# A sign moved ahead of two silus on ScalarE, and a gate product moved ahead of the weight sums on VectorE

**Trace summary.** The page is one execution under the profiler, slowest core; times in us unless marked ns, Lnnn a source line. Parts: engine busy times, 40 slices in busy tenths (PEclk is TensorE's granted clock), DMA queues, the critical chain, the costliest instruction groups (busy, mean ns, idle before and its releaser), DMA issues.

```text
span 6939.3 us, 85879 instructions; the slowest of 8 cores (6885.3 to 6939.3 us)
## 1 busy us (share of the span) xinstructions
PE 5836.0 (84%) x25970; PEld 2589.4 (37%) x26057; DVE 4560.7 (66%) x5790; ACT 2495.6 (36%) x3160; POOL 386.0 (6%) x262
## 2 busy tenths in 40 slices
PE   2129999888888889996988994099999999988999
PEld 0014433333333334442433441044444444433444
DVE  3747777888888777647775544955555555577743
ACT  5666664545454100106655642033333333300000
POOL 0000001333333100000000000000000000000000
PEclk6569999999999999997999997599999999999999
DMA  9987876787778768754687465022222222276935
GB/s 322 330 299 271 286 272 201 216 226 228 221 222 225 212 192 254 217 158 125 193 258 227 152 187 171 6 83 89 88 86 88 88 88 87 99 226 180 266 113 131
DMA packets 446291, 1280.90 MB, mean 185 GB/s; under 512 B 41024, under 2 KB 131472, under 8 KB 376208
## 3 DMA queue, kind: packets, MB, share of 16 engines
q1 hardware_dynamic: 239152, 865.34, 40.0%
q10 hardware_dynamic: 206688, 410.06, 19.7%
HBM read 983.74 MB, written 291.50 MB: 184 GB/s over the span
## 4 chain that ended last, share of the span: by engine, by line
PE 50%; DVE 21%; DMA 16%; issue 7%; ACT 5%; ACTq 1%; DVEq 1%; SPq 0%
PE pb L598 27%; PE pb L671 13%; PE pb L725 9%; DMA wraw<-wgu 4%; DMA gst<-g1d 3%; ACT sgn L1461 2%; DVE ta L957 2%; DMA adn<-wst 2%; DVE tb L957 2%; DMA wst<-wo 2%; DVE gst L1123 2%; DMA x1d<-otmp 1%; DVE gmax L995 1%; DVE u L1011 1%; DMA xs<-x_cT 1%
## 5 line engine op out<-in xcount | busy, mean ns | idle before, releaser
L671 PE MATMUL pb<-qb,aring 128*128 128x512 f16 x6144 | 1353.7, 383 | 81.3 <-DVE qb L1144 39.3
L598 PE MATMUL pb<-blk,sx 128*128 128x512 f16 x6144 | 1388.6, 379 | 36.5 <-DVE u L1047 24.1
L598 PE MATMUL pb<-blk,ta 128*128 128x512 f16 x4096 | 986.5, 397 | 158.4 <-DVE c L1056 157.6
L598 PE MATMUL pb<-blk,tb 128*128 128x512 f16 x4096 | 925.8, 379 | 1.4 <-ACT u L1543 1.3
L671 PEld LDWEIGHTS pb<-qb,aring 128*128 128x128 fp8e4 x6144 | 603.9, 98 | 831.3 <-issue 126.0
L598 PEld LDWEIGHTS pb<-blk,sx 128*128 128x128 f16 x6144 | 598.5, 98 | 769.5 <-issue 53.7
L598 PEld LDWEIGHTS pb<-blk,ta 128*128 128x128 f16 x4096 | 410.5, 101 | 701.9 <-issue 268.8
L598 PEld LDWEIGHTS pb<-blk,tb 128*128 128x128 f16 x4096 | 400.5, 98 | 485.6 <-issue 3.7
L995 DVE TENSOR_TENSOR gmax<-pb,gmax 128x512 f32<-128x512 f32 x512 | 354.3, 692 | 331.1 <-ACT pb L1500 292.9
L1531 ACT ACTIVATE c<-pb 128x512 f32<-128x512 f32 x256 | 150.1, 595 | 1036.1 <-PE pb L598 1036.1
L1123 DVE TENSOR_TENSOR gst<-gst,q2t 128x512 f32<-128x512 f32 x512 | 350.9, 685 | 67.1 <-DMA gst<-g1d 66.3
(11 more groups left out here) (202 smaller groups left out, 6578.1 us busy)
## 6 DMA issues: line engine op xcount, KB each, us to landing
raw<-wgu SPq DMA_DIRECT2D x128, 1024.0 KB, 8.3
raw<-wdn SPq DMA_DIRECT2D x128, 1024.0 KB, 6.8
gst<-g1d SPq DMA_DIRECT2D x512, 256.0 KB, 5.4
aring<-adn SPq DMA_DIRECT2D x224, 512.0 KB, 5.3
wraw<-wgu ACTq DMA_DIRECT2D x64, 1024.0 KB, 11.0
wraw<-wgu SPq DMA_DIRECT2D x64, 1024.0 KB, 10.6
g1d<-c ACTq DMA_DIRECT2D x256, 256.0 KB, 2.5
g1d<-u ACTq DMA_DIRECT2D x256, 256.0 KB, 2.7
```

Of the source, the lines that this page charges most:

```text
L598: m = e.matmul(out=pb[bank + p][:], lhsT=w[:, i * 128:(i + 1) * 128], rhs=BLK(i, b, p), start=start and i == 0, stop=stop and i == 7, skip ...
L671: m = e.matmul(out=pb[c][:], lhsT=ARING(n)[:, k * 128:(k + 1) * 128], rhs=QB(p, role, k), start=(k == 0), stop=(k == 31))
```

**Starting point.**

| what | value |
|---|---|
| time, median of 3 runs | 6923.96 us (6918.15 to 7085.11) |
| the profiled execution's own time | 6940.84 us |
| its span, slowest core | 6939.3 us |
| TensorE, busy | 5836.0 us (84%) |
| VectorE, busy | 4560.7 us (66%) |
| ScalarE, busy | 2495.6 us (36%) |
| GpSimd, busy | 386.0 us (6%) |
| TensorE waiting ahead of the `ta` matmuls of L598 | 158.4 us, 157.6 of it for VectorE's L1056 |
| mean of one of these matmuls | 397 ns (379 ns for those with `tb` and `sx`) |

**Task.**

```python
def bitlinear(x, w):          # activations rounded to -128..127, weights to -1, 0, 1
    return jnp.einsum('btc,oc->bto', _quant_act(x), _quant_weight(w))
h = bitlinear(x, w_gate_up)   # w_gate_up: (16384, 2048)
a, b = jnp.split(h, 2, axis=-1)
h = jax.nn.silu(a) * b
return bitlinear(h, w_down)   # w_down: (2048, 8192)

x = x + 0.5 * ffn(layernorm(x))
x = x + attention(layernorm(x))
x = x + 0.5 * ffn(layernorm(x))
```

**Change tried.** On VectorE the two `g1` products of a pass now come before the three sums of the next pass's blocks (`sums(j + 1)`) and after the ternary step of its second row, in both gate-up stages. On ScalarE, in the first stage, the sign of the next pass's second row comes before the two `silu1` activations instead of after them.

```diff
@@ vector_program, gu
                         e.tensor_tensor(out=U3(p), in0=pb[2 + p][:], in1=U3(p), op=ALU.add).then_inc(
                             S["dve"], tick("dve", st, "c22", j, p))
-                    if j + 1 < NJ:
-                        if first:
-                            ternary(j + 1, 1)
-                        sums(j + 1)
+                    if first and j + 1 < NJ:
+                        ternary(j + 1, 1)
                     for p in range(2):
                         e.wait_ge(S["pe"], at("pe", st, "M4", j, p))
                         e.wait_ge(S["act"], at("act", st, "silu1", j, p))
                         e.tensor_tensor(out=C1(j, p), in0=C1(j, p), in1=pb[p][:], op=ALU.mult).then_inc(
                             S["dve"], tick("dve", st, "g1", j, p))
+                    if j + 1 < NJ:
+                        sums(j + 1)
@@ scalar_program, gu
                         e.activation(out=U3(p), in_=pb[p][:], func=AF.Copy).then_inc(
                             S["act"], tick("act", st, "u3", j, p))
+                    if first and j + 1 < NJ:
+                        sign(j + 1, 1)
                     for p in range(2):
                         e.wait_ge(S["dve"], at("dve", st, "phi1", j, p))
                         e.activation(out=C1(j, p), in_=C1(j, p), func=AF.Silu).then_inc(
...
                     if first:
                         if j + 1 < NJ:
                             row_store(j + 1, 0, "tern", j + 1, 0)
-                            sign(j + 1, 1)
                         if j > 0:
                             unit_stores(j - 1)
```

**Predicted.** The prediction took TensorE to bound the second stage and expected VectorE to become the limit in the first stage's late passes. Gains of 50 us late and 33 us early gave 6924 - 83 = 6841 us, between 6775 and 6895 us.

**After the run.** The edit saved 1.0% of the run time.

The kernel after takes 0.9898 of the time before, with a 95% interval of 0.987 to 0.9927: 6847.86 and 6849.37 us in the executions that this goes by, against 6914.71 to 6923.96 us before, so faster by 1.0%, inside 2%.

The account below looks back on a forecast made before the run.

Parts of the forecast that it names:

- the second gate-up stage: Second gate-up stage: TensorE busy for a whole 900 us stretch, VectorE for 516 us, so the change gains nothing there.
- the gate product: First gate-up stage, late part: the product TensorE waits for, behind a ternary step and three sums; starts some 4 us earlier.
- the late passes: Late part of the first gate-up stage: 1.2 us a pass gained for 41 passes, 50 us.
- TensorE's gap: First stage, late part: TensorE waits 52.8 us before the first product, 3.1 us a pass, for the gate product.
- wait for the sign: First stage, late part: a ternary step waits 30.6 us, nearly all for its sign, 1.8 us a pass, which the change removes.
- the store's wait: First stage, late part: VectorE's ternary of down weights waits 13.4 us for a store, expected to take back part of 1.8 us.
- the early passes: Early part of the first gate-up stage: 1.5 us a pass gained for 22 passes, 33 us.
- wait for raw down weights: First stage, early part: ScalarE waits for these weights; TensorE's wait for a copy comes from this and will stay.
- `ta` matmuls: First stage, late part: TensorE's matmuls before the first product average 431 ns against 379 ns, another 1.7 us a pass.
- The rival: First stage: the sign waits for its weights, holding silus and gate product by 1 us a pass, 6985 us; chance 0.02.

**Why the prediction was right.**

**The stage without the change's effect.** The prediction said that the second gate-up stage would gain nothing, since TensorE was busy throughout. It took 1527.3 us before and 1526.6 us after, each on the kernel's slowest core.

**The place of the gain.** It said that the sign would fit into the time in which ScalarE waited for the second silu, and that the gate product would come some 4 us earlier. In one late pass of each kernel it starts 7.3 us after the start of `M3` before and 2.8 us after, and TensorE's wait for it, 157.6 us over the kernel before, has gone.

**The main cause of what was measured** is that the late passes of the first stage (23 to 63) are bound by VectorE's work and waits, and that TensorE's gap costs time only as far as it lengthens these. The change took away VectorE's waits for the signs, and a wait of VectorE for a store, which the change does not move, took half of that back. In 1000 us of that part VectorE's three waits before were 57.0 us for the second row's sign, 17.9 us for the first row's sign and 36.8 us for the store of the down weights, 111.7 us or 3.3 us in each of 34 passes. After, the signs' waits are gone and the store's is 75.8 us, 2.2 us in each of 35 passes. The difference, 1.1 us, is the 1.01 us by which a late pass became shorter.

This account alone proves nothing, since on any engine whose work stays the same the waits shrink by what the pass does; what shows the cause is what moving one wait did. With the stores of the down weights issued earlier as well, ahead of the sign, a late pass fell by another 1.90 us, and the kernel to 0.9767 of its time before (0.9566 to 0.9969). In the kernel before, the same move of the stores gave 0.43 us. TensorE's gap was 105.1 us in those 1000 us of the kernel before, 3.1 us a pass, and all of it closed for a gain of 1.01 us, so two thirds of it did not come out as time. The sign's move alone left 71.0 us of the gap and gave a late pass of 28.55 us; the gate product's alone left 53.7 us and gave 28.68 us, against 29.42 us before and 28.41 us with both. The gate product helps VectorE as well: with it alone the wait for the first row's sign, which ScalarE takes only after one of TensorE's products, fell from 17.9 to 1.9 us. Either one shortens VectorE's chain, and the store takes the rest.

**The sizes.** For the late passes the prediction had 1.2 us x 41 = 50 us: 1.8 us of wait for the sign, less what the store's wait would take back. Measured: 1.01 us x 40 = 40 us. The mechanism is the predicted one, but two of its sizes were off and partly cancelled. It had missed the first row's sign, whose wait of 0.5 us a pass also goes, and it had the store's share too low: that wait grew by 1.1 us a pass. For the early passes it had 1.5 us x 22 = 33 us, with the wait for raw down weights staying; measured 1.74 us x 22 = 38 us, and ScalarE's wait for those weights went from 67.7 to 63.8 us in 400 us. Nearly all of the early gain is the sign's: its move alone took 1.66 us off an early pass, the gate product's alone 0.40 us. The sum was 83 us and the first stage became 80 us shorter from its first sum to its last; that they are so close is partly luck, since the late part had been put 10 us too high and the early one 5 us too low. The whole kernel went from between 6915 and 6924 us to between 6848 and 6849 us; 6841 us had been forecast.

**The clock.** The prediction listed 1.7 us a pass for `ta` matmuls (32 a pass) at 431 ns instead of 379, and rightly left it out of the sum. These matmuls take 379 ns in the same stretch now, while those with `sx` and `tb` rose from 379 to 388 and 387 ns, where TensorE's new waits are; the estimate from these rows is 1.0 us a pass won on TensorE. But in the late passes TensorE was not what the pass waited for.

**The rival** was that the sign, ahead of the silus, would wait for its weights and cost 1 us a pass, for 6985 us (64 passes make it 6988). No wait for them shows before these signs in the late part: ScalarE's second silu waits for VectorE for 44.9 us in 500 us, as it did before (67.9 us), and the sign lies in that time.

**What to carry to other kernels.**

Closing a gap on the busiest engine is worth only as much as the chain that comes next allows. Before counting it, add up the waits of the second engine on its own chain, line by line, and ask which of them ends with a fixed event, such as a store that frees a buffer; that wait can take back part of what the others lose (here it grew by 1.1 us a pass when the others lost 2.2). Where it does, move the issue of that event forward together with the change: here the same move was worth 0.4 us a pass by itself and 1.9 us behind the change.

**What the runs showed of the hardware.**

A store of down weights (448 KB) took a median of 10.3 us from issue to landing in 1100 to 2100 us of the kernel before. Two stores of 256 KB took 4.4 us (`g1d<-u`) and 8.5 us (`g1d<-c`) in the same stretch, so the bytes alone do not set it. The Trainium skill, "DMA: Bandwidth & Descriptors", section "Anatomy of one DMA — SWDGE (gpsimd) path", gives about 2 us and the bytes at 436 GB/s for one DMA issued by GpSimd, from which 3.1 us would be an estimate for 448 KB. The trace has three times that for stores that ScalarE issues beside other transfers (77% busy), and here the measurement decides.

VectorE's product of two SBUF tiles (L1011) took 1053 ns on average from 1100 to 2100 us of the kernel before, where GpSimd works, and 683 ns in the second stage, where it doesn't; the sum `S4` (L1033) 1398 ns from 1500 to 2000 us and 693 ns in the second stage. The Trainium skill, "SBUF — State Buffer", section "SBUF: two separate sides", says that VectorE with two SBUF inputs and GpSimd take turns on a shared pair of ports, whole instructions at a time. The trace agrees. From 1200 to 2000 us 22 of the products overlap no GpSimd instruction and took 681 to 685 ns; 32 overlap one and took 1049 to 1582 ns. It is not the transfers: from 700 to 1100 us, where they are 74% busy and GpSimd does nothing, the two lines took 683 and 692 ns. And the sums with one input in PSUM (L1002) took 677 to 687 ns in the late part, though each overlaps a GpSimd instruction.

```profile
L1011 DVE TENSOR_TENSOR u<-u 128x512 f32<-128x512 f32 x66 | 66.9, 1053 | 0.0
L1002 DVE TENSOR_TENSOR u<-pb,u 128x512 f32<-128x512 f32 x68 | 46.3, 681 | 0.0
```

```profile
L1011 DVE TENSOR_TENSOR u<-u 128x512 f32<-128x512 f32 x30 | 19.3, 683 | 0.0
```

The first two lines are from 1100 to 2100 us of the kernel before, the last from its 700 to 1100 us.

TensorE ran the first matmuls after a gap of 4.5 us at half speed: in the pass before the change the weight loads followed each other at 0.43 us instead of 0.21 us, the 1.2 GHz level instead of 2.4 GHz, with a granted clock of 0.50 from 1648 to 1652 us. The granted clock of 1600 to 2100 us rose from 0.93 to 0.97 when the gaps became shorter, and to 1.00 with the stores moved as well (the slowest core of each; over the eight cores 0.93 to 0.96, 0.96 to 0.98 and 0.99 to 1.00).
